# GpSimd's instruction stream written out as gathers, its other work given to ScalarE, in a relational graph layer on one core

## What was changed

GpSimd now issues the direct gathers as straight-line code, with constant offsets straight out of `direct_src`, and no store, index copy, base DMA or memset between them; the first 64 columns of `direct_src` come in a DMA of their own, issued first. ScalarE's table turns are written out; it issues the `x_direct` stores after given turns (`STORES_DUE`), the base DMAs after turns 2 and 4, and zeroes `hT` in pieces of 1024 columns. The table gathers are straight-line too: they read `row_index` without a copy by VectorE, and write a ring of 8 groups of 4 tiles in the space of `w_high` in place of 16 slots. Eight small gathers of 127 down to 16 rows, whose data nobody reads, follow the last one, with a wait for them. TensorE's loop takes two turns per pass, and the last direct transform and its adds come before the remaining group. Declarations of semaphores and of `ring_rows` (a view of `w_high`, `(s f)` with `f` = 64) are left out below.

```diff
@@ -64,10 +64,15 @@
 RING = 4
 RING_AT = 2 * ROW
 ROWS_AT = RING_AT + RING * DIRECT_PER_TURN * F
-BEHIND = 2
-FOUND_LAP = 3
-FLAG_LAP = 8
 KEY_TURN = 12
+HEAD = 8 * DIRECT_PER_TURN
+BATCH = 16 * DIRECT_PER_TURN
+RING_GROUPS = 8
+TABLE_TURNS = NODE_TILES // 2
+BASES_STORED_TURN = 2
+BASES_LOADED_TURN = 4
+ZERO_TURN = 14
+ZERO_COLUMNS = 1024
 RES_CHUNKS = TURNS - 1
 RES_NODES = NODES_PADDED // RES_CHUNKS
 assert DIRECT_TILES % GROUP == 0 and TURNS % RING == 1 and RES_NODES * RES_CHUNKS == NODES_PADDED
@@ -80,6 +85,22 @@
 WIDE = 512
 WIDE_WINDOWS = -(-N_NODES // WIDE)
 H_COLUMNS = max(WIDE_WINDOWS * WIDE, N_NODES + WINDOW)
+PROBES = (127, 126, 124, 120, 112, 64, 32, 16)
+ZEROES = [(c, min(c + ZERO_COLUMNS, end)) for begin, end in ((0, RING_AT), (ROWS_AT, H_COLUMNS))
+          for c in range(begin, end, ZERO_COLUMNS)]
+RING_ZEROES = [(c, min(c + ZERO_COLUMNS, ROWS_AT)) for c in range(RING_AT, ROWS_AT, ZERO_COLUMNS)]
+
+
+def stores_due():
+    due, b = [], 0
+    for i in range(TABLE_TURNS):
+        upto = min(TURNS, int((11.4 * i + 19) / 10.1))
+        due.append(list(range(b, max(b, upto))))
+        b = max(b, upto)
+    return due, list(range(b, TURNS))
+
+
+STORES_DUE, STORES_LEFT = stores_due()
 
 GP = 78
 GJ = (GROUPS - 1) // GP
@@ -365,68 +389,20 @@
             nc.gpsimd.affine_select(out=combine[:, :], in_=combine[:, :], compare_op=ALU.not_equal, fill=1.0,
                                     base=-F, pattern=[[-1, F]], channel_multiplier=1).then_inc(constants, 1)
 
-            pool.wait_ge(s_direct_src, 16)
-
-            def gather_direct(b, s, lap):
-
-                wait(pool, direct_stored[s], 16 * lap)
-                nc.gpsimd.tensor_copy(direct_index[:, s, :],
-                                      direct_src[:, bass.ds(b * DIRECT_PER_TURN, DIRECT_PER_TURN)]
-                                      ).then_inc(direct_copied, 1)
-                pool.wait_ge(direct_copied, b + 1)
-                pool.sem_inc(wait_carrier, 1)
+            for b in range(TURNS):
+                s = b % RING
+                if b == 0:
+                    pool.wait_ge(s_direct_head, 16)
+                if b * DIRECT_PER_TURN == HEAD:
+                    pool.wait_ge(s_direct_src, 16)
+                if b >= RING:
+                    pool.wait_ge(direct_stored[s], 16 * (b // RING))
                 for k in range(DIRECT_PER_TURN):
+                    tile = b * DIRECT_PER_TURN + k
                     pool.indirect_dma_start(
                         out=direct_rows[:, s, k, :], out_offset=None, in_=x_rows,
-                        in_offset=bass.IndirectOffsetOnAxis(ap=direct_index[:, s, k:k + 1], axis=0),
-                    ).then_inc(direct_gathered[s * DIRECT_PER_TURN + k], 16)
-
-            def store_direct(b, s, lap):
-                for k in range(DIRECT_PER_TURN):
-                    pool.wait_ge(direct_gathered[s * DIRECT_PER_TURN + k], 16 * (lap + 1))
-                pool.sem_inc(wait_carrier, 1)
-                pool.dma_start(x_direct[b, :, :], direct_rows[:, s, :, :].rearrange("p k f -> p (k f)")
-                               ).then_inc(direct_stored[s], 16)
-
-            for b in range(RING):
-                gather_direct(b, b, 0)
-                if b >= BEHIND:
-                    store_direct(b - BEHIND, b - BEHIND, 0)
-
-            def laps(first, last):
-                with pool.Fori(first, last) as lap:
-                    for s in range(RING):
-                        gather_direct(RING * lap + s, s, lap)
-                        store_direct(RING * lap + s - BEHIND, (s - BEHIND) % RING, lap if s >= BEHIND else lap - 1)
-
-            laps(1, FOUND_LAP)
-
-            pool.wait_ge(bases_found, 1)
-            pool.dma_start(base_dram[0:GP * GJ].rearrange("(p n) -> p n", p=GP), base_g[:, :]).then_inc(bases_stored, 16)
-            pool.dma_start(span_dram[0:GP * GJ].rearrange("(p n) -> p n", p=GP), span_g[:, :]).then_inc(bases_stored, 16)
-            pool.dma_start(base_dram[GP * GJ:GROUPS].unsqueeze(0), last_bs[:, 0:1]).then_inc(bases_stored, 16)
-            pool.dma_start(span_dram[GP * GJ:GROUPS].unsqueeze(0), last_bs[:, 1:2]).then_inc(bases_stored, 16)
-            pool.dma_start(direct_base_dram.rearrange("(p n) -> p n", p=TURNS), base_d[:, :]).then_inc(bases_stored, 16)
-            pool.dma_start(direct_span_dram.rearrange("(p n) -> p n", p=TURNS), span_d[:, :]).then_inc(bases_stored, 16)
-            pool.wait_ge(bases_stored, 96)
-            pool.dma_start(base_row[:, :], base_dram.partition_broadcast(P)).then_inc(bases_loaded, 16)
-            pool.dma_start(span_row[:, :], span_dram.unsqueeze(0)).then_inc(bases_loaded, 16)
-            pool.dma_start(direct_base_row[:, :], direct_base_dram.partition_broadcast(P)).then_inc(bases_loaded, 16)
-            pool.dma_start(direct_span_row[:, :], direct_span_dram.unsqueeze(0)).then_inc(bases_loaded, 16)
-            laps(FOUND_LAP, FLAG_LAP)
-
-            pool.wait_ge(flag_ready, 1)
-            pool.wait_ge(w_copied, 4)
-            nc.gpsimd.memset(hT[:, 0:RING_AT], 0.0).then_inc(h_zeroed, 1)
-            nc.gpsimd.memset(hT[:, ROWS_AT:H_COLUMNS], 0.0).then_inc(h_zeroed, 1)
-            laps(FLAG_LAP, TURNS // RING)
-            for b in range(TURNS // RING * RING, TURNS + BEHIND):
-                if b < TURNS:
-                    gather_direct(b, b % RING, b // RING)
-                store_direct(b - BEHIND, (b - BEHIND) % RING, (b - BEHIND) // RING)
-            for s in range(RING):
-                pool.wait_ge(direct_stored[s], 16 * len(range(s, TURNS, RING)))
-            nc.gpsimd.memset(hT[:, RING_AT:ROWS_AT], 0.0).then_inc(h_zeroed, 1)
+                        in_offset=bass.IndirectOffsetOnAxis(ap=direct_src[:, tile:tile + 1], axis=0),
+                    ).then_inc(direct_gathered[s], 16)
 
             for s in range(2 * UNITS):
                 pool.wait_ge(stored[s], 16 * (NODE_TILES // 2))
@@ -454,7 +430,23 @@
 
             group_span, direct_span = modes(pool)
             with pool.If((group_span < WINDOW) & (direct_span < NARROW)):
-                gather_groups(FIRST_GROUP, TURNS)
+                for n in range(GROUPS - FIRST_GROUP):
+                    slot = n % RING_GROUPS
+                    if n >= RING_GROUPS:
+                        pool.wait_ge(window_summed, n - RING_GROUPS + 1)
+                    for k in range(min(GROUP, EDGE_TILES - (FIRST_GROUP + n) * GROUP)):
+                        tile = (FIRST_GROUP + n) * GROUP + k
+                        rows = P if tile < EDGE_TILES - 1 else LAST_TILE_ROWS
+                        pool.indirect_dma_start(
+                            out=ring_rows[0:rows, slot * GROUP + k, :], out_offset=None, in_=table,
+                            in_offset=bass.IndirectOffsetOnAxis(ap=row_index[0:rows, tile:tile + 1], axis=0),
+                        ).then_inc(group_gathered[slot], 16)
+                for j, rows in enumerate(PROBES):
+                    pool.indirect_dma_start(
+                        out=gathered_rows[0:rows, j, :], out_offset=None, in_=x_rows,
+                        in_offset=bass.IndirectOffsetOnAxis(ap=direct_src[0:rows, j:j + 1], axis=0),
+                    ).then_inc(probed, 16)
+                pool.wait_ge(probed, 16 * len(PROBES))
             with pool.Else():
                 gather_groups(0, ALL_TURNS)
 
@@ -513,6 +505,17 @@
                     pe.wait_ge(gathered[slot], 16 * (turn + 1))
                     last = nc.tensor.matmul(psum[0:F, q * BANK:q * BANK + width], gathered_rows[0:rows, slot, :],
                                             rhs(k, rows), start=(k == 0), stop=(k == tiles - 1))
+                last.then_inc(window_summed, 1)
+
+            def sum_ring(q, slot, lap, done, tiles=GROUP, last_rows=P):
+                pe.wait_ge(select_ready, done)
+                pe.wait_ge(sum_free, done)
+                pe.wait_ge(group_gathered[slot], 16 * GROUP * lap + 16 * tiles)
+                for k in range(tiles):
+                    rows = last_rows if k == tiles - 1 else P
+                    last = nc.tensor.matmul(psum[0:F, q * BANK:q * BANK + WINDOW],
+                                            ring_rows[0:rows, slot * GROUP + k, :], select[0:rows, q % 2, k, :],
+                                            start=(k == 0), stop=(k == tiles - 1))
                 last.then_inc(window_summed, 1)
 
             def tail(g):
@@ -565,22 +568,24 @@
             pe.wait_ge(constants, 9)
             group_span, direct_span = modes(pe)
             with pe.If((group_span < WINDOW) & (direct_span < NARROW)):
-                def both(i):
+                def both(i, parity, lap):
                     for q in range(QUADS):
                         n = QUADS * i + q
-                        sum_group(q, i, narrow(q), WINDOW, n + 1, n + 1)
+                        sum_ring(q, parity * QUADS + q, lap, n + 1)
                         if q < 2 and not (isinstance(i, int) and i == 0):
```

(98 more changed lines are left out.)

## The computation

```python
W = jnp.einsum('rb,bio->rio', comp, basis)
msg = node_feats[src] * norm
seg = etype.astype(jnp.int32) * N + dst
s = jax.ops.segment_sum(msg, seg, num_segments=R * N).reshape(R, N, -1)
h = jax.nn.relu(jnp.einsum('rni,rio->no', s, W) + bias)
res = jax.nn.relu(node_feats @ res_w.T + res_b)
y = h + res
gnn = (y - mean(y)) * rsqrt(var(y) + BN_EPS) * gamma + beta
out = layernorm(x + gnn)
```

## Where the time went without the edit

| | us |
|---|---|
| measured time, median of 3 | 2237.19 |
| profiled execution's span | 2228.7 |
| TensorE matmul busy | 1536.1 (69%) |
| VectorE busy | 1296.2 (58%) |
| ScalarE busy | 661.2 (30%) |
| GpSimd busy | 1627.7 (73%) |
| 1043 table gathers on GpSimd, busy | 1027.2, 985 ns each |
| 520 direct gathers on GpSimd, busy | 500.1, 962 ns each |
| first table gather starts | 784.59 |

### Its profile

One profiled execution on the slowest core, in us unless ns is written; L12 is line 12 of the kernel. 1 busy time (PEld: TensorE's weight loads), 2 busy tenths in 40 slices (PEclk: granted clock), 3 DMA queues, 4 the chain that ended last, 5 costly groups with the idle time before them and its releaser, 6 DMA issues.

```text
span 2228.7 us, 43990 instructions
## 1 busy us (share of the span) xinstructions
PE 1536.1 (69%) x12063; PEld 1026.8 (46%) x12112; DVE 1296.2 (58%) x4200; ACT 661.2 (30%) x1105; POOL 1627.7 (73%) x1740
## 2 busy tenths in 40 slices
PE   4989999899920057766677666676676667667738
PEld 2434333333300046655555555555555555555628
DVE  6756566766610056666666666666666666666664
ACT  4333333333310023233333323333323333333232
POOL 6767777777777777777777777777777777777751
PEclk8999999999965567898988999989999998898769
DMA  9999999999951111111111111111111111111101
GB/s 339 363 391 395 397 396 395 375 397 397 396 202 47 51 43 39 38 39 37 38 38 37 39 39 38 38 39 39 38 38 39 38 38 38 38 37 38 36 7 58
DMA packets 153186, 307.94 MB, mean 138 GB/s; under 512 B 37675, under 2 KB 71154, under 8 KB 152835
## 3 DMA queue, kind: packets, MB, share of 16 engines
q1 hardware_dynamic: 96849, 238.62, 28.0%
q0 software_dynamic: 55616, 68.82, 11.6%
q10 hardware_dynamic: 704, 0.32, 0.0%
HBM read 81.84 MB, written 225.77 MB: 138 GB/s over the span
## 4 chain that ended last, share of the span: by engine, by line
POOL 48%; issue 23%; DMA 14%; PE 9%; DVE 4%; POOLq 1%; DVEq 1%; ACT 0%; ACTq 0%
POOL gathered_rows L435 26%; POOL h_arena L379 20%; DMA gathered_rows<-message_table,index_slot 13%; PE psum L514 4%; PE psum L552 2%; PE psum L616 2%; POOL x_direct L388 2%; DVE index_slot L858 2%; POOL direct_index L373 1%; DVE y_stage L1064 1%; PE psum L538 0%; DMA x_direct<-h_arena 0%; DMA direct_src<-src_cols 0%; DVE y_stage L870 0%; DVEq L858 0%
## 5 line engine op out<-in xcount | busy, mean ns | idle before, releaser
L435 POOL DMA_INDIRECT gathered_rows<-message_table,index_slot x1043 | 1027.2, 985 | 318.7 <-issue 279.4
L514 PE MATMUL psum<-y_stage,gathered_rows 128*64 128x128 f32 x2086 | 439.3, 313 | 568.3 <-DMA gathered_rows<-message_table,index_slot 537.9
L379 POOL DMA_INDIRECT h_arena<-x_rows,direct_index x520 | 500.1, 962 | 192.9 <-issue 139.0
L514 PEld LDWEIGHTS psum<-y_stage,gathered_rows 128*64 128x64 f32 x2086 | 236.6, 148 | 748.8 <-DMA gathered_rows<-message_table,index_slot 555.2
L870 DVE TENSOR_SCALAR y_stage<-node_iota,dst_key,weight 128x128 f32<-128x128 f32 x1044 | 297.4, 354 | 139.8 <-POOL h_arena L429 139.8
L695 ACT COPY y_stage<-psum 128x512 f32<-128x512 f32 x260 | 267.4, 1029 | 309.7 <-PE psum L552 309.7
L829 DVE COPY y_stage<-psum 128x1024 f32<-128x1024 f32 x196 | 239.7, 1225 | 183.8 <-DMA message_table<-y_stage 128.4
L552 PEld LDWEIGHTS psum<-y_stage,w_pairs 128*64 128x64 f32 x4160 | 331.3, 168 | 0.4 <-ACT y_stage L695 0.3
L552 PE MATMUL psum<-y_stage,w_pairs 128*64 128x64 f32 x4160 | 330.9, 252 | 0.0
L500 PE MATMUL psum<-w_mid,x_hm 128*128 128x512 bf16 x784 | 301.1, 384 | 29.1 <-DVE x_hl L811 24.6
L656 ACT COPY y_stage<-psum 128x1024 f32<-128x1024 f32 x196 | 198.3, 1012 | 394.5 <-DMA message_table<-y_stage 270.2
(11 more groups left out here) (101 smaller groups left out, 955.8 us busy)
## 6 DMA issues: line engine op xcount, KB each, us to landing
message_table<-y_stage SPq DMA_DIRECT2D x392, 512.0 KB, 10.6
gathered_rows<-message_table,index_slot POOLq DMA_INDIRECT x1043, 2.4
x_direct<-h_arena POOLq DMA_DIRECT2D x65, 256.0 KB, 7.1
y_stage<-x_direct SPq DMA_DIRECT2D x260, 64.0 KB
h_arena<-x_rows,direct_index POOLq DMA_INDIRECT x520, 6.5
xT<-x2T SPq DMA_DIRECT2D x1, 6144.0 KB, 29.6
out<-y_stage SPq DMA_DIRECT2D x12, 256.0 KB, 2.0
h_arena<-basis SPq DMA_DIRECT2D x1, 2048.0 KB, 8.2
```

The costliest lines, as they stand in the source:

```text
L379: pool.indirect_dma_start(out=direct_rows[:, s, k, :], out_offset=None, in_=x_rows, in_offset=bass.IndirectOffsetOnAxis(ap=direct_index[:, ...
L435: pool.indirect_dma_start(out=gathered_rows[0:rows, slot, :], out_offset=None, in_=table, in_offset=bass.IndirectOffsetOnAxis(ap=index_slo ...
L514: last = nc.tensor.matmul(psum[0:F, q * BANK:q * BANK + width], gathered_rows[0:rows, slot, :], rhs(k, rows), start=(k == 0), stop=(k == t ...
```

## Forecast, written ahead of the run

GpSimd's descriptor writing was taken to bound the kernel: 2237 less 79 us for the earlier table-gather start and 3 more gave 2155 us, 8 in 10 between 2138 and 2172.

## On the chip

Faster: a run takes 3.0% less time than it did.

The kernel now takes 2168.37 us (median of 4 runs, 2165.89 to 2175.33) against 2237.49 us in the same runs before: a ratio of 0.9697, 95% interval 0.9679 to 0.9715, or 69 us less. The profiled execution's span is 2168.1 us.

A forecast was written before the change was run, and what follows sets the result against it.

The forecast's parts named there:

- an earlier start of the table gathers: GpSimd's seam from direct to table gathers: direct gathers end near 706 us, table gathers start some 79 us earlier.
- The give-back: Direct gathers: late x_direct stores hold batch 58 until about 636 us; batches 58 to 64 then take 70 us.
- ScalarE's fixed store plan: ScalarE's x_direct stores: planned for 11.4 us turns that take about 12.1; batch 54's store issues only near 629 us.
- 87 us between the batches: GpSimd's direct gathers: store issue, index copy and gap between batches all go away, 65 x 1.3 us.
- 100 us with the first load and the end of the phase: Direct stage: 87 us plus earlier first index load and shorter phase end (777 to 784), perhaps 100 us freed.
- the table gathers keep their pace, and the index copies give 3 us: Table gathers: 985 ns + 306 ns over 1043 stays 1346 us; index copies may give up to 10, 3 in the sum.
- The spare gathers: Kernel's end: eight take 10 us after the last real gather (2129.4), GpSimd next wanted at 2144: hidden, barely.
- The feared slowdown: All 1563 written-out gathers: delayed instruction fetch adds 0.07 us each, 109 us against 79 gained, giving 2267 us; slower 0.04.

## Review

### Why the prediction was right, and what it had wrong

The forecast was 2155 us (2138 to 2172), against 2237 before; the kernel takes 2168.4.

**The main cause, an earlier start of the table gathers, was named and sized.** GpSimd writes descriptors for 520 direct and then 1043 table gathers, one every 1.25 us or a little more, and the table gathers could not start before the direct ones were through: the first started 156.5 us after ScalarE's last table copy. Without the store issue, the index copy and the gap of 0.81 us between batches, and without the base DMAs and memsets, the first table gather starts at 708.0 us in place of 784.6. The forecast said 706. With this half of the change alone (the direct gathers written out, and the other work given to ScalarE) the kernel took 2157.88 us against 2235.19, 77.3 us less, and its table gathers started 75.5 us earlier: one for one.

**The give-back was named, and the moment that it sets was right; its size was not.** The forecast said that ScalarE's fixed store plan, written for turns of 11.4 us, would fall behind its turns of 12.1 us, and that the ring of 4 batches would then stop GpSimd. The profile shows 47.0 us in 24 waits for stores, and the batch expected to start at 636 us started at 637.97. With the stores planned for 12.1 us a turn the waits fell to 8.8 us and the time to 2132.9 us, against 2168.4 with the plan as it is. So some 35 us of what the change could bring stay on the table through the plan's two constants.

The forecast reckoned that 87 us between the batches, or 100 us with the first load and the end of the phase, would be freed, and that 21 of them would be given back. (Its product, 65 x 1.3, is 84.5; with the unrounded 1.33 us it is 86.5.) The profiles show about 117 us freed (an estimate: 76.6 us of earlier start, and 47.0 of waits less the 24 gaps of 0.30 us that they cover) and about 40 given back. What it left out is the other work between two batches, in the profile before:

```profile
L420 POOL MEMSET h_arena<- 64x8192 f32 x1 | 7.0, 6962 | 0.0
L421 POOL MEMSET h_arena<- 64x2560 f32 x1 | 2.3, 2268 | 0.0
...
L412 POOL DMA_DIRECT2D base_row<-group_base x1 | 0.6, 560 | 7.0 <-DMA direct_span<-span_d 7.0
```

These are 9.2 us of memsets, and 7.0 us of waiting for the base DMAs, whose ten issues took another 5.8 us. Both errors fall out of the forecast's sum, because it did not take the start of the table gathers from the time freed: it took it from the landing of one late store, of the batch whose slot the seventh batch from the end needs (636 us), and the 70 us of the last 7 batches. While the stores set the pace, that is the right path. With prompt stores the 100 us would have put the start at 685 us; it came at 673.56. So 706 was right by the path that it followed, and the sum of the freed time, 17 us short, did no harm as long as that path held.

**The wrong term is "the table gathers keep their pace, and the index copies give 3 us".** The forecast had looked at the gap between gathers, which did stay (318.7 us before, 318.0 after, over 1043). It had not allowed for the busy time: one gather averages 999 ns in place of 985 in the profiles, and the series takes 1359.4 us in place of 1344.8. Some of the 14 ns lies in the profiled execution of the kernel before, which was quicker than its timed runs: with the direct stage alone changed, the same looped gathers average 990 ns. In times, the second half of the change (table gathers written out into a new ring, no index copies, spare gathers, a new order at the end) costs about 11 us: 0.9697 of the time before with it, 0.9649 without it. The forecast's missing 13 us are these 11 and the 3 us of gain that it had counted instead. No run shows that gain: with VectorE copying the indices as before, read by nobody, the kernel took 2168.5 us, the same.

**What makes these gathers longer is narrowed, not settled.** It is not the ring of 8 groups (with 4 groups 1004 ns and 2170.5 us), not the lost index copies on VectorE (with them kept 995 ns and the same 2168.5 us), and not the new destination, the spare gathers or the order at the end (all undone, 999 ns and 2168.8 us). The written-out code, the wide index tile and the wait on a window sum are left, and were not tried apart. This rests on the times. The mean of a single profile varies too much for it: 994 and 999 ns with the same written-out table gathers, 985 and 990 with the same looped ones. The start of the series does not settle it either: its first 104 gathers averaged 1025 ns with the whole change, but 1007 with the index copies kept and 1008 into the old 16 slots, in kernels that take the same time; with the looped gathers they averaged 992 ns in one profile and 1009 in the other (worked out from the timelines).

The stretching itself can be seen. While no other engine computed, gathers took 0.94 to 0.95 us; beside VectorE's operations one took 1.53. In the whole timeline after the change, 187 of the 1043 table gathers ran while no VectorE instruction did, and none of them took more than 0.95 us; all 199 that took more than 1.05 us overlapped VectorE's. In the other profiles it is the same, with 0.96 us as the longest without VectorE. The busy times by window, then the timelines of GpSimd and VectorE with the whole change:

```profile
665.00:706.00 41.00, 0.00 (x0) 0.00 (x0) 0.00 (x0) 0.00 (x0) 30.94 (x34) 0.50 0.22 52
1300.00:1700.00 400.00, 257.98 (x2827) 228.99 (x2827) 232.51 (x922) 123.08 (x249) 306.31 (x308) 0.85 0.19 38
```

```profile
1041.66 1.53 POOL L440 DMA_INDIRECT w_high<-message_table,row_index  x1 [0.30 <-issue]
1043.50 0.94 POOL L440 DMA_INDIRECT w_high<-message_table,row_index  x1 [0.30 <-issue]
```

```profile
1041.63 0.47 DVE L940 TENSOR_SCALAR y_stage<-key_iota,direct_key 128x512 bf16<-128x512 f32 x1
1042.03 0.15 DVE L963 TENSOR_TENSOR h_arena<-h_arena,psum 64x8 f32 x1
1042.10 0.27 DVE L947 TENSOR_TENSOR y_stage<-y_stage 128x128 f32<-128x128 f32 x1
1042.30 1.10 DVE L910 TENSOR_SCALAR y_stage<-node_iota,dst_key,weight 128x128 f32<-128x128 f32 x4
```

The columns of the windows after the length are busy time and count of TensorE, its weight loads, VectorE, ScalarE and GpSimd, then granted clock, DMA share and GB/s. In the 41 us without other work gathers followed one another every 1.25 us (the 34 in the window include one cut at its edge); in the 400 us of steady work there were 308, or 1.30 us each. The Trainium skill, page "SBUF — State Buffer", section "SBUF: two separate sides", says that VectorE's two-port operations lock GpSimd out of the port pair that it needs to write descriptors. The trace agrees in so far as no table gather stretched without VectorE at work; which VectorE operation it is, and whether it was in such a mode, no run here isolates. Nor do the rows say why VectorE's work should stretch written-out gathers more than looped ones.

**The spare gathers cost no time, as forecast, though they are longer than forecast.** Without them the time is 2168.4 us, the same. The forecast gave them 8 x 1.25 = 10 us. They took 11.6 us from 2067.63 on, since the first one alone took 2.57, and GpSimd then waited 2.9 us for their landing. For most of this time TensorE and VectorE were finishing the last sums. The spare gathers pushed GpSimd's first add by about 1.5 us, for which VectorE waited 0.56 us.

**The feared slowdown did not come.** The forecast's other side was a stream of written-out instructions fetched with a delay of 0.07 us per gather, a price that it took from no row. The gap before a gather is 0.30 us with 1563 written-out gathers, as with looped ones.

### What to carry to other kernels

When an engine is bound by the number of descriptors that it writes, count what stands between two of its gathers, batch by batch, and move it to an engine with idle time: here 1.3 us of it per batch of 8, with memsets and base DMAs of 22 us, came to about 117 us of GpSimd's time, and store waits let 77 us of it through. Count the single pieces of work too, and not only what comes with every batch. A fixed plan for handing buffers back must follow the pace at which the other engine really runs, or a short ring turns the lag into waits; check the plan's constants against the profile after the change, too. And compare the busy time of one instruction as well as the gaps: a change can leave every gap as it was and still stretch each of a thousand gathers.

### What the runs showed of the hardware that was not expected

The busy time of an indirect DMA on GpSimd depends on what runs beside it: 0.94 us with the other engines idle, 1.53 us in the rows above, up to 2.03 us elsewhere in the same timeline, and 985 to 1004 ns on average over the 1043 table gathers in the eight kernels profiled (985 and 990 looped, 994 to 1004 written out). It also depends on the gather itself: the first of the spare ones, of 127 rows, took 2.57 us with VectorE idle, and the third, of 124 rows, 1.31. Both took the same in all four profiles that have them; why is not known. The Trainium skill, page "Perfetto Trace Analysis", section "DMA Instruction — SWDGE (GPSIMD)", says that the profile's end of such an instruction is that of the descriptor writing, not of the transfer. The trace agrees: the 0.9 us of a table gather stand beside a median of 2.5 us from its issue to its landing.
